# A 22-stage transformer kernel on one core: first weights by halves, deep layers written out, result stored in four parts

## The chip, the core and the metric

The kernel runs on one core of a Trainium2 chip. The metric is the device time of one execution in microseconds (us); the value quoted for the kernel is the median of three executions. Engines are named as the profile names them: PE (TensorE; PEld is its weight load), DVE (VectorE), ACT (ScalarE), POOL (GpSimd) and SP (SyncE, which only issues DMAs here). A name with a q behind it (SPq) is that engine's instruction queue.

## What is computed

The input is `x` of 16 batches x 128 tokens x 128 features, with a context of 16 x 120 x 96. Ten stages of three different blocks are followed by four equal deep layers of three stages, 22 stages in all. Each stage is `x = x + f(layernorm(x))`:

```
self attention   q, k, v = h @ wq, h @ wk, h @ wv          (16 heads of 64, or of 8 in the thin stages)
cross attention  q = h @ wq;  k, v = ctx @ wk, ctx @ wv
both             out = softmax(q k^T * scale) v;  x = x + out @ wo + bo
feed forward     x = x + gelu(h @ w1 + b1) @ w2 + b2       (gated: a * gelu(g) in stages 2 and 9)
order            self, cross, gated | thin self, ff, thin cross, ff | self, cross, gated | 4 x (self, cross, ff)
```

Everything is fp32. A projection is done in three passes over values split in a rounded high part and a low part (`hi@lo + lo@hi + hi@hi`), so weights and rows have to be split before PE can use them.

## The kernel before, in words

`x` stays in SBUF as `xs` for the whole kernel. A stage goes over the 16 batches in 8 groups of 2 (`GB = 2`, `NG = 8`). One group of attention has 8 quads of 4 heads; PE makes scores, ACT the exponentials, POOL multiplies them by the reciprocal sums, PE transposes them, ACT evacuates, PE weighs the values, DVE evacuates, PE projects out, DVE adds to `xs`. Groups overlap: group g projects q, k and v of group g+1, and the last group of a stage does so for the next stage. The order on every engine is written by hand; engines meet only at semaphores.

**Loops.** Within an attention stage, the first six groups are an inner loop of three rounds (`pe.Fori(0, NG // 2 - 1)`, L1262 on PE), and the last two are written out. `run_network` (L115 to L127) runs the ten front stages as straight code, then the first three deep layers as one outer loop of three rounds on every engine (L125; its body is three stages), then the fourth deep layer as straight code. Each round's last stage, the feed forward, already starts the attention of the next layer (`start_attention`), so the jump back lies between that start and the first `transpose_probs` (L1065) of the next layer.

**The start.** SP issues DMAs in this order: the first four batches of `x`, the norm parameters, all of wq, wk and wv of stage 0 (`load_attention`, L340), then `load_rest` (the other twelve batches, hidden biases, context, output biases) and wo. DVE takes the statistics of the first four batches, waits for all three weights (`w_loaded`), splits them in six parts (`split_part`, L700 and L702: a cast to `w_hi`, a subtraction to `w_lo`), normalises the first group (`normalise_rows`, L716), and takes and splits the transposed rows (`take_hT`: L738, L745, L747). PE then projects (`start_attention`), and DVE's `take_first_group` evacuates q and k (L784), takes row maxima (L774) and evacuates v (L790). Behind all of that, `statistics_of_rest` takes the statistics of groups 2 to 7 (L668, L675, L681) in one piece. POOL at that time makes the reciprocal deviations (L429, L432), adds the output bias (L439) once `params_loaded` is there, and normalises the probabilities (L451).

**Later weights** are split on POOL (L476, L478), one half matrix in each of the first six groups of a stage. They count in `w_hi_ready`, six to an attention.

**The end.** SP waits until DVE has counted all batches of the last stage in `y_taken`, then stores all of `xs` by one DMA of 1 MB (L395).

```python
    run_list(FRONT, deep_layer(0)[0])
    with eng.Fori(0, DEPTH3 - 1) as layer:
        run_list(deep_layer(layer), deep_layer(layer + 1)[0])
    run_list(deep_layer(DEPTH3 - 1), None)
```

## Time and profile before

| | us |
|---|---|
| three executions | 2872.44, 2877.57, 2879.52 |
| median | 2877.57 |
| the profiled execution | 2875.76 |
| its span, first to last instruction | 2873.9 |
| PE busy in the span | 2732.8 (95%) |
| DVE busy | 2190.7 (76%) |
| ACT busy | 2137.0 (74%) |
| POOL busy | 1338.7 (47%) |

Times inside the span count from its first instruction. The profiled execution took 1.9 us more than its span and lies 1.8 us under the median. A busy share says little of where an edit counts; the three places that this change touches (the first 50 us, the seams between deep layers, the last 6 us) have to be read row by row.

### The profile page before, as it was taken

To read this page: it belongs to the slowest core of one execution; us is meant where nothing else is said; L and a number is where in the kernel's file an instruction comes from. 1 tells how busy PE (TensorE), PEld (TensorE's weight loads), DVE (VectorE), ACT (ScalarE), POOL (GpSimd) and SP (SyncE) were. 2 spreads that over 40 slices of the span, in tenths; PEclk is the share of its full clock that TensorE was granted. 3 is DMA by queue.
4 is the path that set the end of the run, shared out by engine and by line. 5 is a ranking of instruction groups with operands and counts; after the bars stand their busy time and mean duration, and the time that the engine had idled before them with its cause. 6 is when DMAs were issued, how large, how long until landed. Compare 5 with 4: busy or idle time off the path is not lost.

```text
span 2873.9 us, 95300 instructions
## 1 busy us (share of the span) xinstructions
PE 2732.8 (95%) x33408; PEld 2531.7 (88%) x33408; DVE 2190.7 (76%) x5302; ACT 2137.0 (74%) x8462; POOL 1338.7 (47%) x1480
## 2 busy tenths in 40 slices
PE   6999998887889999999999989999999999999998
PEld 6999987776778999989999989999889999899998
DVE  7787866776667887867887778777777887778776
ACT  4887866666666888867888758887678788588885
POOL 3545465434434544555444435454344444344442
PEclk9999998897789999999999999999999999999999
DMA  4000000001000000000000100000000000000000
GB/s 113 0 4 2 1 1 12 0 1 38 17 10 13 16 15 1 19 16 2 22 9 1 27 10 0 23 9 18 9 10 22 10 0 19 16 1 1 2 0 16
DMA packets 39465, 36.38 MB, mean 13 GB/s; under 512 B 13008, under 2 KB 33744, under 8 KB 39088
## 3 DMA queue, kind: packets, MB, share of 16 engines
q1 hardware_dynamic: 39216, 33.14, 4.3%
q8 instruction: 146, 2.39, 0.3%
q14 instruction: 103, 0.84, 0.1%
HBM read 32.09 MB, written 1.05 MB: 12 GB/s over the span
## 4 chain that ended last, share of the span: by engine, by line
PE 83%; issue 6%; DVE 5%; POOL 2%; ACT 2%; DVEq 1%; DMA 1%; POOLq 0%; SPq 0%; ACTq 0%
PE score_ps L1050 14%; PE pT_both L1075 13%; PE pT_both L1021 9%; PE pT_both L1023 8%; PE pT_both L1022 8%; PE pT_both L1065 8%; PE pT_both L1087 7%; PE score_ps L1087 6%; PE score_ps L1021 3%; PE score_ps L1023 2%; PE score_ps L1022 2%; PE pT_both L1298 2%; POOL probs L451 2%; ACT probs L562 2%; PE pT_both L1017 1%
## 5 line engine op out<-in xcount | busy, mean ns | idle before, releaser
L451 POOL TENSOR_TENSOR probs<-probs,rinv 128x480 f32<-128x480 f32 (+1 forms) x896 | 895.1, 1016 | 1128.9 <-DVE rinv L779 1119.9
L562 ACT ACTIVATE probs<-score_ps,negmax 128x128 f32<-128x128 f32 (+1 forms) x3584 | 1243.1, 399 | 111.9 <-DVE negmax L774 105.5
L562 ACT ACTIVATION_READ_ACCUMULATOR probs<-score_ps,negmax 128x1 f32 x3584 | 871.6, 243 | 0.0
L774 DVE TENSOR_REDUCE negmax<-score_ps 128x4 f32<-128x480 f32 (+1 forms) x896 | 541.6, 665 | 258.3 <-PE score_ps L1050 257.1
L572 ACT ACTIVATE pT<-pT_both 128x1024 f32<-128x1024 f32 (+1 forms) x448 | 438.2, 1021 | 295.0 <-PE pT_both L1065 285.5
L1050 PE MATMUL score_ps<-qkT 64*128 64x120 f32 (+3 forms) x7168 | 470.1, 290 | 2.0 <-ACT qkT L549 1.6
L1050 PEld LDWEIGHTS score_ps<-qkT 64*128 64x128 f32 (+1 forms) x7168 | 435.7, 200 | 8.6 <-issue 4.5
L1075 PE MATMUL pT_both<-pT,v_sb 120*64 120x128 f32 (+3 forms) x7168 | 431.8, 289 | 2.1 <-ACT pT L572 2.1
L1075 PEld LDWEIGHTS pT_both<-pT,v_sb 120*64 120x64 f32 (+3 forms) x7168 | 369.2, 138 | 34.3 <-issue 4.6
L784 DVE TENSOR_SCALAR qkT<-pT_both 128x512 f32<-128x512 f32 (+1 forms) x526 | 352.9, 674 | 19.3 <-PE pT_both L1023 16.6
L1065 PE MATMUL pT_both<-ident,probs 64*120 64x64 f32 (+1 forms) x7168 | 281.2, 228 | 77.2 <-POOL probs L451 53.3
L1065 PEld LDWEIGHTS pT_both<-ident,probs 64*120 64x120 f32 (+1 forms) x7168 | 245.8, 139 | 112.8 <-issue 87.4
L1021 PE MATMUL pT_both<-h_lo,w_hi 128*128 128x256 f32 x963 | 287.3, 298 | 5.3 <-DVE outT L797 3.4
L797 DVE COPY outT<-pT_both 128x512 f32<-128x512 f32 (+1 forms) x448 | 271.5, 641 | 14.2 <-PE pT_both L1075 13.1
L1023 PE MATMUL pT_both<-h_hi,w_hi 128*128 128x256 f32 x963 | 273.6, 284 | 0.0
L1022 PE MATMUL pT_both<-h_hi,w_lo 128*128 128x256 f32 x963 | 273.1, 284 | 0.0
L1087 PEld LDWEIGHTS pT_both<-wo_sb,outT 128*128 128x128 f32 x1776 | 221.4, 196 | 15.5 <-issue 3.1
L1087 PE MATMUL pT_both<-wo_sb,outT 128*128 128x128 f32 x1776 | 223.5, 279 | 3.4 <-DVE outT L797 3.4
L716 DVE TENSOR_SCALAR xhat<-xs,mv,rstd 128x128 f32 (+1 forms) x352 | 206.4, 626 | 6.5 <-issue 5.0
L1021 PEld LDWEIGHTS pT_both<-h_lo,w_hi 128*128 128x128 f32 x963 | 185.6, 193 | 28.0 <-issue 19.8
L1087 PEld LDWEIGHTS score_ps<-wo_sb,outT 128*128 128x128 f32 x1552 | 188.3, 192 | 14.7 <-ACT probs L562 6.4
L439 POOL TENSOR_TENSOR xs<-xs,obias 128x256 f32<-128x256 f32 (+2 forms) x176 | 128.2, 731 | 156.5 <-DVE xhat L716 144.0
(79 smaller groups left out, 4900.8 us busy)
## 6 DMA issues: line engine op xcount, KB each, us to landing
w_raw<-L_xattn_w_qkv SPq DMA_DIRECT2D x12, 512.0 KB, 4.6
w_raw<-L_xattn_w_kv SPq DMA_DIRECT2D x8, 384.0 KB, 5.5
wo_sb<-L_xattn_w_sa_o SPq DMA_DIRECT2D x8, 256.0 KB
w_raw<-L_xattn_w_q SPq DMA_DIRECT2D x4, 512.0 KB, 3.8
wo_sb<-L_xattn_w_ca_o SPq DMA_DIRECT2D x8, 256.0 KB
obias<-out_biases SPq DMA_DIRECT2D x1, 1408.0 KB, 13.0
w_raw<-L_xattn_Wq SPq DMA_DIRECT2D x2, 512.0 KB, 4.2
wo_sb<-L_xattn_Wo SPq DMA_DIRECT2D x4, 256.0 KB
```

Source lines behind the costliest of these rows:

```text
L451: nc.gpsimd.tensor_tensor(p, p, r, ALU.mult).then_inc(probs_ready, 1)
L562: e = nc.scalar.activation(probs[:, q % 4, h, 0:keys], score_ps[q % 4][:, h, 0:keys], ACT.Exp, bias=negmax[:, q % 4, h:h + 1], accum_out=s ...
L572: nc.scalar.activation(dst, both[0:keys, :, :].rearrange("p half (n s) -> p half n s", s=64), ACT.Copy).then_inc(pT_ready, 2)
L774: nc.vector.tensor_reduce(negmax[:, q % 4, :], score_ps[q % 4][:, :, 0:keys], AX.X, ALU.max, negate=True).then_inc(negmax_ready, 1)
L784: nc.vector.tensor_scalar(qkT[:, c, 0:GN + GB * a.keys], bank[:, 0:GN + GB * a.keys], a.root_scale, None, ALU.mult).then_inc(dve_qk_ready, ...
L1021: nc.tensor.matmul(dst, l_hi, r_lo, start=True, stop=False)
L1022: nc.tensor.matmul(dst, l_lo, r_hi, start=False, stop=False)
L1023: return nc.tensor.matmul(dst, l_hi, r_hi, start=False, stop=True)
L1050: m = nc.tensor.matmul(score_ps[(2 * r + odd) % 4][:, h, 0:a.keys], qkT[lo:lo + a.space, c, i * S:(i + 1) * S], qkT[lo:lo + a.space, c, GN ...
L1065: m = nc.tensor.transpose(halves(both[:, half, :])[0:keys, odd, h, :], probs[rows, q % 4 + odd, h, 0:keys], ident[rows, rows])
L1075: m = nc.tensor.matmul(av_ps[q // 2 % 2][lo:lo + a.space, a.out_cols(h)], v_sb[0:a.keys, q // 4, c * 128 + lo:c * 128 + lo + a.space], pT[ ...
L1087: m = nc.tensor.matmul(bank[:, 0:D], outT[:, slot, c, :], wo_sb[:, a.slot, c, :], start=(c == 0), stop=(c == a.chunks - 1))
```

## The change

1. SP loads the first 512 columns of wq and of wk of stage 0 by DMAs of their own, on a new semaphore `first_w_loaded`; then the second halves, then wv, on `w_loaded`.
2. DVE waits only for the first halves before it splits them, with the first group's normalising between the two; it splits the second halves behind `take_hT`. POOL splits wv in two parts. PE waits for all parts only ahead of its first v projection.
3. `statistics_of_rest` is cut: groups 2 and 3 behind the evacuation of chunk 2 of q and k, group 4 behind that of chunk 4, groups 5 to 7 where all six were. DVE waits for `x_loaded` ahead of the first evacuation.
4. The outer loop over deep layers becomes a Python loop: all four layers are straight code.
5. The store is four DMAs, of 8, 4, 2 and 2 batches, each issued once its batches are final.

```diff
-    with eng.Fori(0, DEPTH3 - 1) as layer:
+    for layer in range(DEPTH3 - 1):
         run_list(deep_layer(layer), deep_layer(layer + 1)[0])
...
+            def load_first(a):
+
+                q, k, v, wo = attn_w[a.number]
+                for lo, done in ((0, first_w_loaded), (512, w_loaded)):
+                    for n, w in enumerate((q, k)):
+                        sp.dma_start(w_raw[:, n, lo:lo + 512], w[:, lo:lo + 512]).then_inc(done, 16)
+                sp.dma_start(w_raw[:, 2, :], v).then_inc(w_loaded, 16)
+                return wo, SLOT
...
-            sp.wait_ge(y_taken, B * STAGES + 1)
-            sp.dma_start(out.rearrange("b s d -> s b d"), xs[:, :, :]).then_inc(stored, 16)
-            sp.wait_ge(stored, 16)
+            tokens_out = out.rearrange("b s d -> s b d")
+            parts = ((0, 4 * GB), (4 * GB, 6 * GB), (6 * GB, 7 * GB), (7 * GB, B))
+            for lo, hi in parts:
+                sp.wait_ge(y_taken, B * (STAGES - 1) + hi + 1)
+                sp.dma_start(tokens_out[:, lo:hi, :], xs[:, lo:hi, :]).then_inc(stored, 16)
+            sp.wait_ge(stored, 16 * len(parts))
...
             inverse_deviation(0, 0)
+            pool.wait_ge(w_loaded, 16 * QKV_DMAS)
+            for part in range(FIRST_V_PARTS):
+                cols = slice(part * 512, part * 512 + 512)
+                nc.gpsimd.tensor_copy(w_hi[:, 0, 2, cols], w_raw[:, 2, cols]).then_inc(first_v_hi, 1)
+                pool.wait_ge(first_v_hi, part + 1)
+                nc.gpsimd.tensor_tensor(w_lo[:, 0, 2, cols], w_raw[:, 2, cols], w_hi[:, 0, 2, cols], ALU.subtract)\
+                    .then_inc(w_split, 1)
             pool.wait_ge(params_loaded, 48)
...
                 qk(2)
                 if stats is not None:
                     stats(NG - 2)
+                if between is not None:
+                    between((2, 3))
                 qk(4)
+                if between is not None:
+                    between((4,))
                 row_max(Q, 0, a.keys)
...
                 if between is not None:
-                    between()
+                    between((5, 6, 7))
...
             first = FRONT[0]
-            for part in range(W_PARTS):
-                split_part(first, part // 2, part % 2)
+            dve.wait_ge(first_w_loaded, 32)
+            split_first(0, 0)
             normalise_rows(0, 0, 0)
+            split_first(1, 0)
             take_hT(0, 0, 0)
+            dve.wait_ge(w_loaded, 16 * QKV_DMAS)
+            split_first(0, 1)
+            split_first(1, 1)
             normalise_rows(0, 1, 0)
-
-            def statistics_of_rest():
-
-                dve.wait_ge(x_loaded, 16)
-                for b in range(2 * GB, B, GB):
-                    statistics(b, b, GB).then_inc(stats_ready, 1)
+            dve.wait_ge(x_loaded, 16)
+
+            def statistics_of_rest(groups):
+
+                for g in groups:
+                    statistics(g * GB, g * GB, GB).then_inc(stats_ready, 1)
...
                 pe.wait_ge(hT_ready, a.stage * NG + 1)
-                pe.wait_ge(w_split, (a.number + 1) * W_PARTS)
+                if f is not None:
+                    pe.wait_ge(w_split, (a.number + 1) * W_PARTS)
...
                     dve_done(5)
+                    if f is None:
+                        pe.wait_ge(w_split, W_PARTS)
                     project_v(a, 0, 0, av_ps[1])
```

`split_first(matrix, half)` is `split_part` for the first stage with constant addresses and its own order (first halves of q and k, then second halves). The weights of POOL's later splits keep their order; their `w_hi_ready` count is two lower, since the v parts of stage 0 count in `first_v_hi`.

On DVE the start of the program stood like this before, from the branch into the block to the first row maxima (L700 and L702 are `split_part`, L716 is `normalise_rows`, L738 to L747 are `take_hT`, L784 evacuates q and k):

```order
L675 BN_AGGR mv_rows<-bnst 128x2 x2
L681 COPY mv<-mv_rows 128x4
L700 CAST w_hi<-w_raw 128x512
L702 TENSOR_TENSOR w_lo<-w_raw,w_hi 128x512
...
L716 TENSOR_SCALAR xhat<-xs,mv,rstd 128x128 x2
L738 TENSOR_SCALAR hT<-pT_both,norm_sb 128x256
L745 CAST h_hi<-hT 128x256
L747 TENSOR_TENSOR h_lo<-hT,h_hi 128x256
L716 TENSOR_SCALAR xhat<-xs,mv,rstd 128x128 x2
L784 TENSOR_SCALAR qkT<-pT_both 128x512 x3
L774 TENSOR_REDUCE negmax<-score_ps 128x4 x2
```

The same stretch of DVE now (L716 and L718 split, L733 normalises, L755 to L764 are `take_hT`, L801 evacuates, L692 to L705 are statistics):

```order
L716 CAST w_hi<-w_raw 128x512
L718 TENSOR_TENSOR w_lo<-w_raw,w_hi 128x512
L733 TENSOR_SCALAR xhat<-xs,mv,rstd 128x128 x2
L716 CAST w_hi<-w_raw 128x512
...
L764 TENSOR_TENSOR h_lo<-hT,h_hi 128x256
L716 CAST w_hi<-w_raw 128x512
...
L801 TENSOR_SCALAR qkT<-pT_both 128x512 x2
L692 BN_STATS bnst<-xs 128x6 x2
...
L801 TENSOR_SCALAR qkT<-pT_both 128x512
L692 BN_STATS bnst<-xs 128x6 x2
...
L791 TENSOR_REDUCE negmax<-score_ps 128x4 x2
```

Six splits stood ahead of the first xhat; now one does, one more ahead of hT, and two ahead of the first evacuation. Three groups of statistics stand among the evacuations, ahead of the first row maximum.

On PE the seam between two deep layers stood like this before, at the end of the outer loop's body and the start of what follows it (L1021 to L1023 are the last v projection, L125 is the outer loop, L1065 the transposes of probabilities):

```order
L1021 MATMUL pT_both<-w_lo,h_hi 128x512
L1022 MATMUL pT_both<-w_hi,h_lo 128x512
L1023 MATMUL pT_both<-w_hi,h_hi 128x512
L125 REGISTER_ALU
L125 COMPARE_AND_BRANCH
L1262 UNCONDITIONAL_BRANCH
L1262 ISA
L1155 REGISTER_ALU
L159 ISA
L1065 MATMUL pT_both<-ident,probs 128x64 x16
```

The same seam of PE now, which is there three times (behind each of the first three layers):

```order
L1046 MATMUL pT_both<-w_lo,h_hi 128x512
L1047 MATMUL pT_both<-w_hi,h_lo 128x512
L1048 MATMUL pT_both<-w_hi,h_hi 128x512
L1290 UNCONDITIONAL_BRANCH
L1290 ISA
L1183 REGISTER_ALU
L160 ISA
L1090 MATMUL pT_both<-ident,probs 128x64 x16
```

The branch back over the whole body is gone, and what follows the seam is what already followed it where the fourth layer begins. Nothing of the layers' own work is moved.

## Rows read from the trace of the kernel before

**Rows 1.** The page, part 1: busy time and share of each engine.
```profile
PE 2732.8 (95%) x33408; PEld 2531.7 (88%) x33408; DVE 2190.7 (76%) x5302; ACT 2137.0 (74%) x8462; POOL 1338.7 (47%) x1480
```

**Rows 2.** Timeline, 0 to 21 us: start, duration, engine, operation, [idle before it].
```profile
1.78 0.43 SPq L340 DMA_DIRECT2D w_raw<-L_xattn_sa_wq  x1
...
6.81 1.02 POOL L432 TENSOR_TENSOR rstd<-ve,half 128x4 f32<-128x4 f32 x1 [0.18 <-POOL ve L429]
...
9.40 0.43 DVE L700 CAST w_hi<-w_raw 128x512 fp32r<-128x512 f32 x1 [3.15 <-DMA w_raw<-L_xattn_sa_wv]
...
15.78 0.60 DVE L716 TENSOR_SCALAR xhat<-xs,mv,rstd 128x128 f32<-128x128 f32 x2
...
17.23 0.54 DVE L738 TENSOR_SCALAR hT<-pT_both,norm_sb 128x256 f32<-128x256 f32 x1 [0.85 <-PE pT_both L1017]
...
18.61 0.58 PE L1021 MATMUL pT_both<-h_lo,w_hi 128*128 128x256 f32 x1 [1.42 <-DVE h_lo L747]
...
20.30 0.69 DVE L784 TENSOR_SCALAR qkT<-pT_both 128x512 f32<-128x512 f32 x1 [1.23 <-PE pT_both L1023]
20.41 1.42 POOL L439 TENSOR_TENSOR xs<-xs,obias 128x256 f32<-128x256 f32 x2 [12.58 <-DMA obias<-out_biases]
```

**Rows 3.** DMA issues of the whole run: operation, count, size, us to landing.
```profile
out<-xs SPq DMA_DIRECT2D x1, 1024.0 KB, 5.1
...
w_raw<-L_xattn_sa_wq SPq DMA_DIRECT2D x1, 512.0 KB, 4.4
...
xs<-x SPq DMA_DIRECT2D x1, 256.0 KB, 2.9
...
norm_sb<-norms SPq DMA_DIRECT2D x1, 22.0 KB, 2.7
```

**Rows 4.** Lines 747, 476, 478: durations (ns) min/median/max over the whole run.
```profile
L747 DVE TENSOR_TENSOR h_lo<-hT,h_hi x176: 424/1132/1190, 18.1 to 2861.1; 128x256 fp32r<-128x256 f32 x176
...
L476 POOL CAST w_hi<-w_raw x78: 603/708/809, 43.7 to 2603.0; - x78
...
L478 POOL TENSOR_TENSOR w_lo<-w_raw,w_hi x78: 1260/1273/1290, 44.5 to 2604.0; - x78
```

**Rows 5.** Timeline, 26 to 46 us.
```profile
26.48 1.28 DVE L784 TENSOR_SCALAR qkT<-pT_both 128x512 f32<-128x512 f32 x2
...
35.40 0.47 DVE L668 BATCH_NORM_STATS2 bnst<-xs 128x6 f32<-128x128 f32 x2
...
42.14 2.48 DVE L774 TENSOR_REDUCE negmax<-score_ps 128x4 f32<-128x512 f32 x4
...
45.28 0.38 PE L1021 MATMUL pT_both<-h_lo,w_hi 128*128 128x256 f32 x1 [1.35 <-DVE outT L797]
```

**Rows 6.** PE's timeline: into stage 7, into layer 4, and back to layer 2.
```profile
888.00 2.04 PE L1050 MATMUL score_ps<-qkT 64*128 64x128 f32 x32
...
2489.37 1.43 PE L1065 MATMUL pT_both<-ident,probs 64*128 64x64 f32 x32 [2.01 <-DVE v_sb L790]
...
2490.55 3.48 PE L1050 MATMUL score_ps<-qkT 64*128 64x128 f32 x32
...
1692.67 0.55 PE L1065 MATMUL pT_both<-ident,probs 64*128 64x64 f32 x5 [4.74 <-issue]
1694.94 1.75 PE L1065 MATMUL pT_both<-ident,probs 64*128 64x64 f32 x27 [1.72 <-issue]
```

**Rows 7.** Line 797 in each deep layer's stretch: durations (ns), first and last start (us).
```profile
L797 DVE COPY outT<-pT_both x64: 675/678/691, 1300.6 to 1644.6; 128x512 f32<-128x512 f32 x64
...
L797 DVE COPY outT<-pT_both x64: 675/678/691, 1700.9 to 2044.5; 128x512 f32<-128x512 f32 x64
...
L797 DVE COPY outT<-pT_both x64: 677/677/691, 2100.3 to 2444.0; 128x512 f32<-128x512 f32 x64
...
L797 DVE COPY outT<-pT_both x64: 677/678/693, 2495.3 to 2839.4; 128x512 f32<-128x512 f32 x64
```

**Rows 8.** Windows: us, busy time of PE, PEld, DVE, ACT, POOL, granted clock, DMA.
```profile
442.00:840.00 398.00, 328.75 (x3978) 287.72 (x3979) 275.37 (x703) 263.35 (x1112) 179.62 (x198) 0.81 0.05 12
```

More of the change, by code:

```diff
@@ L36 @@
 W_PARTS = 6
+FIRST_V_PARTS = 2
 class Attention:
@@ L143, in next_attention @@
     if a.layer is not None:
-        return None if isinstance(a.layer, int) else Attention(a.stage + 2, a.number + 1, layer=a.layer + 1)
+        return None if a.layer == DEPTH3 - 1 else Attention(a.stage + 2, a.number + 1, layer=a.layer + 1)
     later = [s for s in FRONT if isinstance(s, Attention) and s.number == a.number + 1]
@@ L265, in build @@
         params_loaded = sem("params_loaded")
+        first_w_loaded = sem("first_w_loaded")
         w_loaded = sem("w_loaded")
+        first_v_hi = sem("first_v_hi")
         wo_loaded = [sem(f"wo{i}_loaded") for i in range(2)]
@@ L368, in load @@
                 if isinstance(stage, Attention):
-                    wo, width = load_attention(stage)
                     if stage is FRONT[0]:
+                        wo, width = load_first(stage)
                         load_rest()
+                    else:
+                        wo, width = load_attention(stage)
                     load_wo(stage, wo, width, wo_free_after(stage))
@@ L476, in split_part @@
                 nc.gpsimd.tensor_copy(hi, raw).then_inc(w_hi_ready, 1)
-                pool.wait_ge(w_hi_ready, a.number * W_PARTS + matrix * 2 + half + 1)
+                pool.wait_ge(w_hi_ready, a.number * W_PARTS - FIRST_V_PARTS + matrix * 2 + half + 1)
                 nc.gpsimd.tensor_tensor(lo, raw, hi, ALU.subtract).then_inc(w_split, 1)
@@ L686, in statistics, with split_first @@
                 return keep_moments(b, n, count)
-            def split_part(a, matrix, half):
-                hold(dve, w_loaded, (a.number + 1) * (16 * QKV_DMAS), dve_held)
-                n = a.number * W_PARTS + matrix * 2 + half
+            def split_first(matrix, half):
+                n = half * 2 + matrix
                 cols = slice(half * 512, half * 512 + 512)
-                def part(t):
-                    return t.rearrange("p a n -> p (a n)")
-                raw = part(w_raw[:, bass.ds(matrix, 1), cols])
-                hi = part(w_hi[:, a.slot, bass.ds(matrix, 1), cols])
-                lo = part(w_lo[:, a.slot, bass.ds(matrix, 1), cols])
-                nc.vector.tensor_copy(hi, raw).then_inc(w_hi_ready, 1)
+                nc.vector.tensor_copy(w_hi[:, 0, matrix, cols], w_raw[:, matrix, cols]).then_inc(w_hi_ready, 1)
                 dve.wait_ge(w_hi_ready, n + 1)
-                nc.vector.tensor_tensor(lo, raw, hi, ALU.subtract).then_inc(w_split, 1)
+                nc.vector.tensor_tensor(w_lo[:, 0, matrix, cols], w_raw[:, matrix, cols], w_hi[:, 0, matrix, cols],
+                                        ALU.subtract).then_inc(w_split, 1)
             def split_w1(f):
```

## The prediction

> **What bounds the kernel now.** I read the page first, then the timeline at the places that the change touches, then the table of DMA issues and the windows. PE is busy 95% of the span [rows 1], so only what lets PE start sooner, removes a wait of PE, or shortens what follows its last matmul is worth time. Elsewhere DVE, ACT and POOL work beside PE, and the change leaves them alone.
>
> At the start DVE waits 3.15 us, until 9.40, for wv, though its first use of a weight is of wq. Then it makes six splits in 15.78 - 9.40 = 6.38 us (1.06 each) before it normalises the first rows, and PE's first projection starts at 18.61 [rows 2].
>
> At the seam into layer 4, where straight code follows, PE waits 2.01 us for DVE's last copy of v. Where the loop jumps back it waits 4.74 us on "issue", that is for nothing that the trace records, makes 5 matmuls, and waits another 1.72 us [rows 6]. At the end, the store of 1 MB is issued when the last batch is added, and lands 5.1 us later [rows 3].
>
> The sum is made against the profiled execution: 2875.76, with a span of 2873.9. The median, 2877.57, lies 1.8 above it.
>
> **Part 1: the deep layers written out.** The clean measure is the distance between the first outT copies of successive layers (numbered 1 to 4). Layer 1 to 2: 1700.9 - 1300.6 = 400.3. Layer 2 to 3: 399.4. Layer 3 to 4, where the loop is left by falling through: 395.0 [rows 7]. So the two jumps back cost 5.3 + 4.4 = **9.7 us**, booked in full. That a layer's inside gains nothing is in the same rows: first to last outT copy is 344.0, 343.6 and 343.7 us in the looped layers, where addresses and waits come from registers, and 344.1 in layer 4, where they are constants [rows 7]. Ends of the term: 8 us, should each new seam cost 0.9 more than the one into layer 4; 12 us, should PE's clock stay up through the new seams. Behind the seam into layer 4 thirty-two score matmuls took 3.48 us, behind that into stage 7 only 2.04 [rows 6]; two such differences are 2.9 us.
>
> **Part 2: the start.** The first halves of q and k are 512 KB, issued where wq was, at 1.78; wq, of the same size, landed after 4.4 us [rows 2, 3], so both are there at about 6.2. DVE's first split runs about 6.4 to 7.5, inside its wait for the deviations: rstd is done at 6.81 + 1.02 = 7.83 [rows 2]. xhat runs 7.85 to 8.45, the second split to 9.5. That split covers PE's two transposes, since hT followed xhat's start by 17.23 - 15.78 = 1.45 us, and from hT's start to PE's first projection there were 18.61 - 17.23 = 1.38 [rows 2]: 10.9.
>
> Now POOL gets in the way. It starts to split wv when that lands, at about 9.3, and works two casts and two subtractions long, 2 x (0.6 + 1.27) = 3.8 us and a little between them [rows 4], until about 13.7. `h_lo` takes 424 ns at best and 1132 as a median, when it mostly falls beside POOL [rows 4], so 0.7 more: PE starts at **11.6**, 7.0 earlier than before. DVE then splits the second halves, 2.1 us, plus 0.9 for one of the two subtractions falling beside POOL (an estimate: h_lo's 0.7, a bit more for twice the columns), and normalises group 1, 0.6 [rows 2]. It is at the first evacuation at 15.3, for a chunk that PE has had ready since 11.6 + 1.69 = 13.3. That is 5.0 earlier than 20.30 [rows 2], not 7.0.
>
> From there the moved statistics count. A group costs (42.14 - 35.40)/6 = 1.1 us [rows 5]. Chunk 0 and chunk 2 are evacuated by 16.7, groups 2 and 3 take 2.2, chunk 4 takes 0.65, group 4 1.1, two row maxima 1.25 (half of the 2.48 for four), chunks 5 and 6 1.3: done at 23.2, against 26.48 + 1.28 = 27.76 [rows 5]. So **4.6 us** of the 7.0 are left, and PE waits a new 2 us, ahead of the first v projection, for chunk 5; queued behind that wait are scores, which ACT and DVE need next. What follows (maxima, exponentials, v) is the same chain as before. Behind it DVE has three groups of statistics instead of six, 3.3 us less. The row maxima at 42.14 then wait for scores and not for statistics, and PE's wait of 1.35 us for outT at 45.28 goes [rows 5]: **1.35 us** more. Late next is nothing on DVE; PE works on.
>
> Costed at nothing: two more DMA issues on SP, 0.43 each [rows 2], since the data before them keep the DMA engines busy; the wait for `x_loaded`, met long before 15.3; the output biases, which POOL has at 20.41 and adds in 1.42 [rows 2], done at about 22, ahead of the first reciprocal sum at 23.3. This cover is thin: biases that land 2 us later make POOL's first normalising late. wv has to be split for the first v projection, at about 22.5, and is at 13.7.
>
> The start gives 4.6 + 1.35 = **5.9 us**. Ends: 3.5, if PE's clock falls to 1.2 GHz in its new 2 us wait (the price of a low stretch is the 1.4 us of part 1) and POOL holds DVE by another us; 7.6, if POOL costs DVE nothing. A rule of the Trainium skill bears on this: "SBUF — State Buffer", section "Who interferes with whom", has DVE and POOL take turns on a shared pair of ports for whole instructions. Rows 4 agree that DVE pays, while POOL's 1260 to 1290 ns never vary, but show no DVE delay over 0.77 us. By the rule a DVE instruction could wait for a whole subtraction of POOL, 1.27 us, twice, and the start would give 4.9 instead of 5.9.
>
> **Part 3: the store.** The last part is 128 KB. Landing took 2.7 us for 22 KB and 2.9 for 256 KB, as loads [rows 3]; I take 2.8 between them, so 5.1 - 2.8 = **2.3 us**. The earlier parts are issued as their groups are done and move beside PE's work. Ends: 1.5 (stores slower than loads) and 3. The Trainium skill, "SBUF — State Buffer", section "The DMA setup-cost knee", speaks against small transfers, with a fixed 2 us or so for each plus bytes at 436 GB/s. Its estimate for the last part alone is 2.3 us, and the sum would be 0.5 better by it.
>
> **Sum.** 9.7 + 5.9 + 2.3 = 17.9. From the profiled 2875.76 that is 2857.9; from the median 2877.57 it is 2859.7. I say **2859**.
>
> **Rivals.**
> A. *The start gives little.* DVE ties the start together, and the change puts 3.3 us of statistics and 2.1 of splits ahead of the first row maximum. If POOL holds DVE through all of its 3.8 us and the clock is low after the new wait, the start gives 2, the sum 14, the time 2863. Against: while DVE takes these statistics POOL has nothing to do but wait for the biases.
> B. *The stall moves.* If the 4.74 + 1.72 us are not the jump's but the first fetch of the attention's code, the new seams keep most of them, part 1 gives 1 us, and the time is 2868.5. Against: the seam into layer 4 has that code in straight form and no such stall [rows 6].
> C. *Slower.* If straight code that runs for the first time has to be fetched at a jump's price of 6.5 us for each of the six stages of layers 2 and 3, that is 39 us against 17.9 saved: 2898. It decides from (17.9 + 8.6)/6 = 4.4 us a stage. Against: layer 1, first pass, took 344.0 us inside and layer 2, second pass, 343.6 [rows 7].
> D. *Phase.* In the thin stages PE's granted clock is 0.81 on average [rows 8]: it rises and falls with PE's waits, and a start 6 us earlier can shift where. The three executions differ by 7.1 us among themselves. This belongs to the range, not to the sign.
>
> **How the numbers follow.** Forecast, with its phase noise, 0.80; A 0.07; B 0.08; C 0.03; others 0.02. A measurement of this kernel tells 0.3%, 8.6 us, from no change. Faster by more (under 2868.9): the forecast, A and a quarter of B, 0.89. Same: the rest of B and half of the others, 0.07. Slower: C and the other half, 0.04. The ends of the terms add to 13 and 22.6, so 2855.0 to 2864.6 from the median; 2 us more each way for the scatter of a median gives 2853 to 2867 (rounded), with A inside.
>
> **What would show it.** Right: PE's first projection at 11 to 12 us; h_lo there about 1.1 us long; the first evacuation at about 15; the next group's maxima no longer behind statistics; 395 us between all four layers; the last store landing in 2.5 to 3 us. Wrong: an "issue" wait of PE over 1 us at the seam into layer 2 or 3 (B), or distances over 400 us (C).

## The result and the profile after

The changed kernel has a median of 2851.82 us (four executions, 2842.4 to 2853.97) against 2876.48 for the kernel before (four, 2872.44 to 2879.52): a ratio of 0.9906, 95% interval 0.9888 to 0.9924. It is faster, as forecast, by 25 us and not by 18; its median lies 1.2 us under the predicted range. The profiled execution took 2853.97, with a span of 2852.2.

The page's part 1 shows that nearly nothing of the work changed: PE is busy 1.5 us longer than in [rows 1], in a span that is 21.7 shorter.

```profile
PE 2734.3 (96%) x33408; PEld 2535.1 (89%) x33408; DVE 2186.9 (77%) x5298; ACT 2137.0 (75%) x8462; POOL 1343.6 (47%) x1484
```

**Start.** DVE's and POOL's timeline of the first 20 us, which answers to [rows 2]:

```profile
7.99 0.43 DVE L716 CAST w_hi<-w_raw 128x512 fp32r<-128x512 f32 x1 [1.66 <-DMA w_raw<-L_xattn_sa_wk]
8.45 0.69 DVE L718 TENSOR_TENSOR w_lo<-w_raw,w_hi 128x512 fp32r<-128x512 f32 x1
9.06 0.60 DVE L733 TENSOR_SCALAR xhat<-xs,mv,rstd 128x128 f32<-128x128 f32 x2
...
11.54 1.38 DVE L764 TENSOR_TENSOR h_lo<-hT,h_hi 128x256 fp32r<-128x256 f32 x1
12.85 0.83 DVE L716 CAST w_hi<-w_raw 128x512 fp32r<-128x512 f32 x1
13.71 1.65 DVE L718 TENSOR_TENSOR w_lo<-w_raw,w_hi 128x512 fp32r<-128x512 f32 x1
15.28 0.41 DVE L716 CAST w_hi<-w_raw 128x512 fp32r<-128x512 f32 x1
...
16.85 1.28 DVE L801 TENSOR_SCALAR qkT<-pT_both 128x512 f32<-128x512 f32 x2
```
```profile
10.69 0.61 POOL L551 CAST w_hi<-w_raw 128x512 fp32r<-128x512 f32 x1 [2.77 <-DMA w_raw<-L_xattn_sa_wv]
11.38 1.26 POOL L553 TENSOR_TENSOR w_lo<-w_raw,w_hi 128x512 fp32r<-128x512 f32 x1
12.58 0.81 POOL L551 CAST w_hi<-w_raw 128x512 fp32r<-128x512 f32 x1
13.47 1.33 POOL L553 TENSOR_TENSOR w_lo<-w_raw,w_hi 128x512 fp32r<-128x512 f32 x1
```

The half matrices are there at 7.95, not at 6.2: q's half landed 3.7 us after its issue at 1.78, k's half 5.7 after its issue at 2.25. While POOL splits v, DVE's subtraction of h takes 1.38 and not 0.43, its cast 0.83 and not 0.42, its subtraction 1.65 and not 0.69. PE's first projection starts at 12.98, DVE's first evacuation at 16.85 (predicted 11.6 and 15.3).

To follow a gain downstream I use a checkpoint: the moment when SP issues the load of the query weights of the stage behind the first attention. It was 180.79 before and is 176.74 now, so this execution's start gave 4.05 against the 5.9 of the prediction.

**Deep layers.** First and last outT copy of each, answering to [rows 7]:

```profile
L814 DVE COPY outT<-pT_both x64: 677/680/692, 1296.5 to 1640.6; 128x512 f32<-128x512 f32 x64
L814 DVE COPY outT<-pT_both x64: 677/681/692, 1690.3 to 2034.1; 128x512 f32<-128x512 f32 x64
L814 DVE COPY outT<-pT_both x64: 677/680/692, 2082.2 to 2426.1; 128x512 f32<-128x512 f32 x64
L814 DVE COPY outT<-pT_both x64: 675/681/692, 2476.6 to 2820.9; 128x512 f32<-128x512 f32 x64
```

The distances are 393.8, 391.9 and 394.4, where 400.3, 399.4 and 395.0 stood: 14.6 us, not 9.7. From first to last copy a layer takes 344 as before, so all of it lies between the last copy of one layer and the first of the next. PE's waits say what went and what came (waiting line, releaser: total us, times, longest). Before:

```profile
PE pT_both L1065 <- issue: 12.7, 6, 4.7
PE pT_both L1065 <- DVE v_sb L790: 10.7, 6, 2.3
PE score_ps L1021 <- DVE h_lo L747: 7.2, 15, 0.7
```

After:

```profile
PE pT_both L1090 <- DVE v_sb L807: 14.6, 8, 2.3
...
PE score_ps L1046 <- DVE h_lo L764: 3.3, 7, 0.8
...
PE pT_both L1090 <- issue: 0.4, 2, 0.2
```

The "issue" waits lose 12.3 us, and two waits for v, of 2.0 each, take their place: 8.4 net. The third row was not in my sum: waits for h_lo, 3.9 us less in the whole run. Between the first outT copies of layers 1 and 4 alone the three are 12.3 less, 4.0 more and 3.6 less (4.8 before, 1.2 now), which is 11.9 of the 14.6. The rest is PE's own work, which took 2.8 us less there (us, busy time of PE, PEld, DVE, ACT, POOL, granted clock, DMA), before and after:

```profile
1300.60:2495.30 1194.70, 1170.53 (x14454) 1093.12 (x14450) 935.77 (x2246) 913.15 (x3610) 550.50 (x600) 0.99 0.04 12
```
```profile
1296.50:2476.60 1180.10, 1167.77 (x14452) 1092.06 (x14449) 931.81 (x2246) 913.64 (x3614) 550.91 (x600) 1.00 0.05 12
```

The distance repeats. From the first outT copy of layer 1 to that of layer 4 it is 1193.6 to 1194.8 us in the three profiles that have the loop as before, and 1177.8 to 1182.1 in the seven that have the layers written out (the changed kernel, e1, e6 to e9, e12): 14.5 us on average. The seams themselves are these (PE's timeline, the seams into layers 2, 3 and 4):

```profile
1684.41 1.97 PE L1090 MATMUL pT_both<-ident,probs 64*128 64x64 f32 x32 [2.01 <-DVE v_sb L807]
1686.15 2.57 PE L1075 MATMUL score_ps<-qkT 64*128 64x128 f32 x32
...
2077.64 1.22 PE L1090 MATMUL pT_both<-ident,probs 64*128 64x64 f32 x32 [2.00 <-DVE v_sb L807]
2078.65 2.04 PE L1075 MATMUL score_ps<-qkT 64*128 64x128 f32 x32
...
2469.67 1.97 PE L1090 MATMUL pT_both<-ident,probs 64*128 64x64 f32 x32 [2.01 <-DVE v_sb L807]
2471.40 3.75 PE L1075 MATMUL score_ps<-qkT 64*128 64x128 f32 x32
```

After the same wait of 2.0 us the same 32 score matmuls take 2.57, 2.04 and 3.75 us, at a granted clock of 0.78, 1.00 and 0.50: the clock is at 1.2 GHz for some of them, for none, and for all.

**Store.** DMA issues, us to landing, answering to [rows 3]:

```profile
out<-xs SPq DMA_DIRECT2D x1, 512.0 KB, 3.2
out<-xs SPq DMA_DIRECT2D x1, 256.0 KB, 2.3
out<-xs SPq DMA_DIRECT2D x2, 128.0 KB, 1.8
```

The last 128 KB land after 1.8 us. From the last addition's start to the end of the span it was 2873.94 - 2868.01 = 5.93 us, and is 2852.2 - 2849.51 = 2.7: 3.2 us. It is 5.9 to 6.0 in all five profiles with the single store, and 2.7 in all nine with the four parts.

4.05 + 14.6 + 3.2 is 21.9, the difference of the spans (21.7). The stages between the checkpoint and the deep layers took 1119.8 us, as before.

### The profile page after: what moved, and what is told of

Its sections match the earlier page's. It is cut to its first block, busy times and chain, and to the rows that moved or that the text cites. A ratio compares the mean times of both kernels' runs of the same rounds, so it can differ in the third digit from the quotient of the medians.

```text
span 2852.2 us, 94051 instructions
## 1 busy us (share of the span) xinstructions
PE 2734.3 (96%) x33408; PEld 2535.1 (89%) x33408; DVE 2186.9 (77%) x5298; ACT 2137.0 (75%) x8462; POOL 1343.6 (47%) x1484
## 4 chain that ended last, share of the span: by engine, by line
PE 83%; issue 6%; DVE 5%; POOL 3%; ACT 2%; DMA 1%; DVEq 0%; SPq 0%; POOLq 0%; ACTq 0%
PE score_ps L1075 13%; PE pT_both L1100 13%; PE pT_both L1046 9%; PE pT_both L1048 8%; PE pT_both L1047 8%; PE pT_both L1090 8%; PE pT_both L1112 7%; PE score_ps L1112 6%; PE score_ps L1046 3%; PE score_ps L1048 2%; PE score_ps L1047 2%; PE pT_both L1326 2%; POOL probs L468 2%; ACT probs L586 1%; PE pT_both L1042 1%
## 5 line engine op out<-in xcount | busy, mean ns | idle before, releaser
L801 DVE TENSOR_SCALAR qkT<-pT_both 128x512 f32<-128x512 f32 (+1 forms) x526 | 353.1, 675 | 17.1 <-PE pT_both L1048 14.5
L1046 PEld LDWEIGHTS pT_both<-h_lo,w_hi 128*128 128x128 f32 x963 | 186.5, 194 | 26.8 <-issue 19.1
L733 DVE TENSOR_SCALAR xhat<-xs,mv,rstd 128x128 f32 (+1 forms) x352 | 206.0, 624 | 4.0 <-issue 2.8
L1112 PEld LDWEIGHTS score_ps<-wo_sb,outT 128*128 128x128 f32 x1552 | 189.2, 192 | 14.5 <-ACT probs L586 6.1
L456 POOL TENSOR_TENSOR xs<-xs,obias 128x256 f32 (+1 forms) x176 | 128.2, 730 | 145.4 <-DVE xhat L733 138.5
```

What stands on the lines that cost most here:

```text
L801: nc.vector.tensor_scalar(qkT[:, c, 0:GN + GB * a.keys], bank[:, 0:GN + GB * a.keys], a.root_scale, None, ALU.mult).then_inc(dve_qk_ready, ...
L1046: nc.tensor.matmul(dst, l_hi, r_lo, start=True, stop=False)
L1112: m = nc.tensor.matmul(bank[:, 0:D], outT[:, slot, c, :], wo_sb[:, a.slot, c, :], start=(c == 0), stop=(c == a.chunks - 1))
```

## The experiments

Each kernel was timed beside executions of the kernel before on the same chip; e1, e2, e4 and e5 share one group of them, e3 and e6 to e8 another, e9 to e12 a third. Where nothing else is said, an edit is made to the kernel before.

**e1, the deep layers written out, alone.**

```diff
-    with eng.Fori(0, DEPTH3 - 1) as layer:
+    for layer in range(DEPTH3 - 1):
```

> The kernel before with the outer loop over deep layers written out and nothing else. Theory 1 (the prediction's): only the two jumps back cost anything, 9.7 us, so the first outT copies of the four layers stand 395 us apart each and the time falls by 9 to 10 us. Theory 2 (from the changed kernel's trace, where they stood 393.8, 391.9 and 394.4 us apart): the jumps cost more than the layer 3 to 4 distance told, because that distance itself held a feed forward that waits on registers; the distances come out at 392 to 394.5, each feed forward with a following layer has its first and last hid 26.7 to 27.1 us apart instead of 28.1, and the time falls by 14 to 16 us. The start and the store are as before: 0.

Measured: 2861.55 (2861.2 to 2862.42), ratio 0.9959 (0.9945 to 0.9973). Distances 393.7, 392.0, 393.2, which is 15.8 less than before. The waits on "issue" are 0.4. The distances are those of theory 2, the median is 13.5 us under its group's 2875.06.

**e4, straight code, but the layer stays in a register.**

```diff
-    with eng.Fori(0, DEPTH3 - 1) as layer:
-        run_list(deep_layer(layer), deep_layer(layer + 1)[0])
+    for once in range(DEPTH3 - 1):
+        with eng.Fori(once, DEPTH3 - 1, DEPTH3 - 1) as layer:
+            run_list(deep_layer(layer), deep_layer(layer + 1)[0])
```

> The kernel before, with the body of the outer loop laid down three times, each copy run once, so that no jump back is taken. In the first two copies the layer number is still a register, in the third it is a constant. If the jump is one cost and the registers another (theory 2), PE's two issue waits at the seams into layers 2 and 3 are gone (2.0 us for DVE's copy of v stays), but layers 1 and 2 keep 28.1 us from first to last hid while layer 3 has 26.7 to 27.1; distances 394.5 to 396, 394.5 to 396, then 392 to 394.5; time 10 to 13 us under before. If registers cost nothing (theory 1), all three feed forwards measure alike. If the stall at the seams were a price of registers and not of the jump, it stays and the distances are 399 to 400.

Measured: 2864.14 (2854.25 to 2865.62), ratio 0.9958 (0.9943 to 0.9972). Distances 395.5, 393.4, 392.4: 13.4 less than before, 2.4 more than e1. From first to last hidden activation a feed forward takes 28.1, 27.6, 27.1 here, 26.8, 26.8, 26.7 in e1, and 28.1, 28.1, 28.2 before (25.1 in the last one everywhere, with no attention behind it). So some 2.5 us of e1's gain are constants in place of registers, and the rest goes with the jumps. The second copy, still on a register, took 27.6 and not the 28.1 that I expected.

**e5, the loop kept, with a hint for its jump back.**

```diff
-    with eng.Fori(0, DEPTH3 - 1) as layer:
+    with eng.bass.Fori(0, DEPTH3 - 1, engines=OrderedEngineSet([eng.engine]), hint_back_edge=True) as layer:
```

```profile
1687.08 0.34 PE L1066 MATMUL pT_both<-ident,probs 64*128 64x64 f32 x4 [2.16 <-DVE v_sb L791]
1688.24 1.76 PE L1066 MATMUL pT_both<-ident,probs 64*128 64x64 f32 x28 [0.83 <-issue]
```

With the hint PE waits for v, as at a seam in straight code, and then 0.83 for nothing recorded; before it was 4.74 and 1.72 [rows 6]. All "issue" waits fall from 12.7 to 2.2. The jump is still there and its stall mostly not, which points to the fetching of the code at its target, and not to the jump as such. The queues that move instructions say the same (queue: packets, MB, share). Before, while PE sat idle from 1687.9 to 1692.7:

```profile
q8 instruction: 2, 0.03, 3.1%
q14 instruction: 3, 0.02, 1.4%
```

With the hint, from 1684 to 1687, ahead of PE's first transposes at 1687.08:

```profile
q8 instruction: 1, 0.02, 2.2%
q14 instruction: 1, 0.01, 1.0%
```

In the wait of 0.83 that follows none of these packets moves. Which engine a packet was for is not recorded, so this supports the reading and does not close it. The median fell by 3.2 us only, where I expected 8 to 11 and the distances gave 6.2. The profiled execution was the fastest of the twelve, and its fourth layer took 345.7 us from first to last copy where 344.1 stood; whether the hint costs time elsewhere is open.

**e2, the store in four parts, alone.** The edit is that of the change.

> The kernel before with the store in four parts and nothing else. The prediction's step: 2.3 us less. The changed kernel's trace says 3.3 us: from the start of the last addition to the end of the span 5.9 before and 2.7 there, the last 128 KB landing in 1.8 us. A rival: the parts save nothing, because the earlier ones delay the last additions; then DVE's last four additions stand further apart than 3.43, 3.22 and 2.73 us.

Measured: 2872.31 (2860.23 to 2875.01), ratio 0.9991 (0.9981 to 1.0002): the time alone can't tell it from no change. The last 128 KB landed in 1.8, and the span ends 2.7 us after the start of the last addition, not 5.9. The rival is out: the last four additions stand 3.43, 3.22 and 2.73 us apart, as before.

**e3, the start alone.** Parts 1 to 3 of the change; the loop and the single store stay.

> The kernel before with the change's start and nothing else (loop and single store stay). In the changed kernel the store for the first attention's query weights was issued 4.05 us earlier than before, where the prediction had booked 5.9. Theory 1 (the start is worth what that checkpoint says, and the deep layers and the store add up beside it): same checkpoint at 176.7, deep layers 400, 399 and 395 apart, time about 2871, ratio 0.9985. Theory 2 (the start is worth its predicted 5.9, and something that came with the other parts took 2 back): checkpoint at 174.9 and about 2869. Milestones of theory 1: PE's first projection at 13.0, DVE's first outT copy of group 0 at 39.5.

Measured: 2864.97 (2854.15 to 2872.89), ratio 0.9961 (0.9946 to 0.9976). The median is faster than both theories said, though the profiled execution (2871.2) is what theory 1 gave. The deep layers stand 400.0, 399.0 and 394.6 apart, as expected; their feed forwards take 27.7, 27.7 and 27.6 where 28.1 stood, with the same loop, which is not explained. The checkpoint is at 174.44, 6.35 earlier than before, and 2.3 earlier than in the changed kernel, because the weights came earlier:

```profile
6.82 0.43 DVE L713 CAST w_hi<-w_raw 128x512 fp32r<-128x512 f32 x1 [0.67 <-DMA w_raw<-L_xattn_sa_wk]
...
10.38 1.38 DVE L761 TENSOR_TENSOR h_lo<-hT,h_hi 128x256 fp32r<-128x256 f32 x1
```

**e6, the changed kernel, POOL splits v after DVE has normalised group 1.**

```diff
             pool.wait_ge(w_loaded, 16 * QKV_DMAS)
+            pool.wait_ge(xhat_ready, 2)
```

> The changed kernel, with POOL's splitting of v held until DVE has normalised group 1, so that DVE's splits of q and k have no POOL work beside them. Theory 1 (the shared path to memory is what lengthened DVE's splits: h_lo 1.38, the third cast 0.83, the third subtraction 1.65): these fall to about 0.43, 0.42 and 0.70, PE's first projection starts at 12.0 instead of 12.98, DVE reaches its first evacuation 2.3 us earlier, and the first outT copy comes 1 to 2.3 us before 39.5; time 2850 to 2851. Theory 2 (DVE is held by something else, or POOL's work only shifts onto the next DVE instructions): the splits shorten but the first evacuation or the first outT copy moves by less than 0.5, time 2852. A loss of up to 1 us shows if v's split becomes the last thing that PE's first v projection, at 24.2, waits for.

Measured: 2849.7 (2844.64 to 2850.64), ratio 0.9907 (0.9893 to 0.9921). DVE's timeline:

```profile
8.32 0.61 DVE L734 TENSOR_SCALAR xhat<-xs,mv,rstd 128x128 f32<-128x128 f32 x2 [1.05 <-POOL rstd L449]
...
10.81 0.43 DVE L765 TENSOR_TENSOR h_lo<-hT,h_hi 128x256 fp32r<-128x256 f32 x1
11.15 0.42 DVE L717 CAST w_hi<-w_raw 128x512 fp32r<-128x512 f32 x1
11.61 0.69 DVE L719 TENSOR_TENSOR w_lo<-w_raw,w_hi 128x512 fp32r<-128x512 f32 x1
...
13.79 0.69 DVE L802 TENSOR_SCALAR qkT<-pT_both 128x512 f32<-128x512 f32 x1
```

The three long instructions are at 0.43, 0.42 and 0.69: theory 1. From xhat to the first evacuation DVE now takes 13.79 - 8.32 = 5.5 us, not 16.85 - 9.06 = 7.8, and to the first outT copy 28.95, not 30.46. The weights were there before 6.12 in this execution, and xhat waited for POOL's deviations. The checkpoint is at 173.51. Of DVE's 2.3 us, 1.5 are left at the first outT copy. In the time, the ratio can't tell this from the changed kernel.

**e7, the changed kernel, all statistics at the end again.**

```diff
-                if between is not None:
-                    between((2, 3))
...
-                if between is not None:
-                    between((4,))
...
-                    between((5, 6, 7))
+                    between((2, 3, 4, 5, 6, 7))
```

> The changed kernel, with all six groups of statistics of batches to come back where they were, behind the first group's copies, so that nothing of them lies ahead of the first row maxima. Theory 1 (moving them was right, as the prediction has it: 3.3 us of DVE's work ahead of the maxima are hidden by PE's projections, and 1.35 us of PE's wait for outT goes): the first row maximum comes about 2 us earlier than 22.31, bound by scores, but the wait of PE for the first outT copy is back, and the second group's maxima come 3.3 us later; the store for the query weights is issued 0.5 to 1.4 us later than 176.74, time 2852.5 to 2853.5. Theory 2 (they stand in DVE's way at the start, where DVE ties everything together): the checkpoint comes up to 2 us earlier, 2850 to 2851.

Measured: 2850.62 (2845.19 to 2856.6), ratio 0.9912 (0.99 to 0.9925); checkpoint 176.59. The first row maximum is at 20.68 instead of 22.31, but the first outT copy at 40.36 instead of 39.52. From xhat to checkpoint it is 167.48, and 167.68, 166.55, 166.62 and 167.01 in the four profiles that have the change's order. Where the statistics stand is worth some half a microsecond on average (167.48 against 166.97), less than these four differ among themselves, so it is not shown. What I had booked for it is in PE's waits for outT: 3.4 us in all, the longest 1.4, in the kernel before; 2.1 and 0.4 in the changed one; 3.1 and 1.1 here. The wait went as forecast, and little of it reached the checkpoint.

**e8, the changed kernel, whole matrices loaded, q on a semaphore of its own.**

```diff
-                for lo, done in ((0, first_w_loaded), (512, w_loaded)):
-                    for n, w in enumerate((q, k)):
-                        sp.dma_start(w_raw[:, n, lo:lo + 512], w[:, lo:lo + 512]).then_inc(done, 16)
+                for n, w in enumerate((q, k)):
+                    sp.dma_start(w_raw[:, n, :], w).then_inc(first_w_loaded if n else first_q_loaded, 16)
```

> The changed kernel, but q, k and v of the first attention are loaded as whole matrices (rows of 4 KB), q first with a semaphore of its own, then k, then v; DVE still splits first halves first. In the changed kernel the two first halves (rows of 2 KB, 512 KB together) landed at 7.95, where the prediction took 6.2 from a whole matrix of 512 KB. Theory 1 (short rows land late): q lands at about 6.2 and k at 7.9, so DVE's first split starts about 6.5, hidden by its wait for the deviations, and PE's first projection starts 1 to 1.3 us before 12.98; v lands at about 9.4, and time is 2850.5 to 2851.5. Theory 2 (bytes, not rows, decide: 512 KB need 6 us from the issue whichever way they are cut): q at about 7.5 and k at 9.3, PE's first projection no earlier than 12.9, 2852 to 2853.

Measured: 2849.97 (2843.95 to 2850.34), ratio 0.9906 (0.9892 to 0.992). The first cast starts at 6.43, as theory 1 has it, but e12 shows that the half matrices do that as well: it tells nothing of rows.

**e12, the changed kernel itself, once more.** No edit.

> The changed kernel itself, once more. Its first two half matrices landed at 7.95 in its profile; the same two loads landed at about 6.8 and 6.1 in the profiles of the two experiments that share its loads (the start alone, POOL after the normalising) and at 8.0 in that with the statistics at the end. Theory 1 (the landing differs from execution to execution by up to 2 us, and the 4.05 us that the start gave in the first profile hold a late landing): DVE's first cast starts anywhere from 6.1 to 8.1 and the checkpoint (the store for the first attention's query weights) follows it by 167.5 to 168.8. Theory 2 (it is the kernel's own): the first cast starts at 8.0 again and the checkpoint is at 176.7. Either way the time is 2850 to 2853.

Measured: 2845.53 (2839.56 to 2848.58), ratio 0.9904 (0.9885 to 0.9923). Theory 1 holds: the first cast starts at 6.43, not 7.99, and the checkpoint is at 174.55, 2.2 us earlier, with nothing changed. It is also below the time that I expected either way. Windows of the thin stages, in the first profile and in this one (us, busy time of PE, PEld, DVE, ACT, POOL, granted clock, DMA); the first:

```profile
437.00:654.00 217.00, 181.19 (x2160) 159.64 (x2158) 155.80 (x397) 144.42 (x595) 99.37 (x110) 0.83 0.03 4
654.00:878.00 224.00, 189.76 (x2184) 167.40 (x2185) 151.46 (x408) 141.52 (x587) 94.52 (x108) 0.81 0.08 21
```

e12:

```profile
434.00:648.00 214.00, 176.20 (x2160) 154.83 (x2160) 156.28 (x400) 145.58 (x602) 100.45 (x110) 0.86 0.03 4
648.00:869.00 221.00, 187.02 (x2188) 164.81 (x2189) 153.91 (x410) 142.60 (x591) 95.17 (x108) 0.82 0.08 21
```

The same 2160 matmuls take 5.0 us less in the first stretch, the next ones 2.7 less, at granted clocks of 0.86 for 0.83 and 0.82 for 0.81. In the whole run PE is busy 2725.5 us for the same 33408 matmuls, and not 2734.3. From the checkpoint to the end of this stretch it is 694.2 us instead of 701.7. That is 7.5 of the 8.2 us by which the two spans of one program differ; the start gave 2.2 more, and the deep layers took 2.0 back.

**e9, the changed kernel with the edits of e6 and e8.**

> The changed kernel with both edits of the start that looked good alone: whole matrices with q's own semaphore, and POOL's split of v after DVE has normalised group 1. If they add, DVE's first normalising is bound by POOL's deviations (about 8.0), PE's first projection starts 2.95 later, at 10.9 to 11.0, DVE's first evacuation 5.5 later at 13.4, the first outT copy at 37, and the checkpoint is at 173.2, 3.5 us before the changed kernel; time 2847 to 2849. If the landing of the first weights was just lucky in the experiments, it is 2849 to 2851.

Measured: 2849.81 (2840.72 to 2851.25), ratio 0.9912 (0.9892 to 0.9932). PE's first projection starts at 11.02 and the checkpoint is at 173.75, within 0.6 of what was expected; the time shows nothing of it.

**e10, the changed kernel, the loop inside each feed forward written out too.**

```diff
-                with dve.Fori(0, NG // 2 - 2) as p:
+                for p in range(NG // 2 - 2):
```

(the same on PE and POOL).

> The changed kernel, with the loop over pairs of groups inside every feed forward (two rounds) written out on POOL, DVE and PE, in all the stages; the attention's inner loop stays. In the kernel with layers on registers the first to last hidden activation of a deep feed forward took 28.1, with constants for the layer 26.8. Theory 1 (registers and addresses that DVE has to work out cost it time, and in the feed forward DVE has no idle time): the loop's own registers still cost, the distance falls to 25.5 to 26.5 and the time by 2 to 5 us (five deep feed forwards and those of the front). Theory 2 (the rest is the next attention's work, and the loop is free): 26.8 again, time 2852. A cost of new code per stage would show as longer distances, 27.5 or more.

Measured: 2842.46 (2835.86 to 2847.05), ratio 0.9894 (0.9872 to 0.9916). From first to last hidden activation it is 25.4, 25.4, 25.3 instead of 27.0, 26.8, 26.7. Theory 1 holds, a little beyond what I gave it. One round of DVE in the changed kernel's feed forward, inside the loop:

```profile
2048.68 0.25 DVE L699 BATCH_NORM_AGGREGATE mv_rows<-bnst 128x2 f32<-128x6 f32 x2
2049.16 0.17 DVE L705 COPY mv<-mv_rows 128x4 f32 x1 [0.24 <-DVE mv_rows L699]
...
2050.67 0.62 DVE L733 TENSOR_SCALAR xhat<-xs,mv,rstd 128x128 f32 x2
2051.27 0.42 DVE L775 TENSOR_TENSOR xs<-pT_both,xs 128x256 f32 x1
```

and one in its straight part:

```profile
2056.17 0.25 DVE L699 BATCH_NORM_AGGREGATE mv_rows<-bnst 128x2 f32<-128x6 f32 x2
2056.56 0.17 DVE L705 COPY mv<-mv_rows 128x4 f32<-128x4 f32 x1
...
2057.88 0.60 DVE L733 TENSOR_SCALAR xhat<-xs,mv,rstd 128x128 f32<-128x128 f32 x2
2058.39 0.42 DVE L775 TENSOR_TENSOR xs<-pT_both,xs 128x256 f32<-128x256 f32 x1
```

From the aggregation to the next addition it is 2.59 with register addresses and 2.22 with constants. In the kernel before, where the layer is in a register too, such rounds also held waits on "issue" of 0.52, 0.57 and 0.25.

**e11, e9 and e10 together.**

> The two experiments beside this one together: start with whole matrices and POOL behind, feed forward written out. If they are independent the gains add: with the larger values 2843 to 2846, ratio 0.989; otherwise no better than the better of the two. The phase of PE's clock in the thin stages moves this by 2.5 us either way.

Measured: 2841.8 (2832.74 to 2845.91), ratio 0.9893 (0.9872 to 0.9914). It has the lowest median of all, but its interval overlaps that of the changed kernel on the same chip (0.9885 to 0.9923), so by the times alone a version better than the change is likely and not shown.

**One fit over all of them.** Each execution has a span and a mean granted clock. A straight line through 133 executions (48 of the kernel before), with one level for each kernel and one slope for all, has a slope of 1.9 us per 0.001 of clock and leaves a scatter of 1.9 us. The slope is not the same everywhere: in the three groups of the kernel before, taken alone, it is 2.0, 1.0 and 2.3. At a clock of 0.970 for all, the spans are:

| kernel | at clock 0.970 | less than before | its own mean clock |
|---|---|---|---|
| before | 2872.0 | | 0.9698 |
| e1, layers | 2861.0 | 11.0 ± 0.9 | 0.9706 |
| e4, layers on registers | 2863.6 | 8.4 ± 0.8 | 0.9717 |
| e5, loop with hint | 2870.2 | 1.8 ± 0.6 | 0.9703 |
| e3, start | 2864.0 | 8.0 ± 0.7 | 0.9709 |
| e2, store | 2869.9 | 2.1 ± 0.6 | 0.9701 |
| changed, first four | 2851.1 | 21.0 ± 1.0 | 0.9715 |
| changed, e12 | 2849.8 | 22.2 ± 0.9 | 0.9735 |
| e10, feed forward | 2842.1 | 29.9 ± 0.9 | 0.9710 |

(± is one standard error.) The parts add up: 11.0 + 8.0 + 2.1 = 21.1. On top of it the changed kernel ran at a higher clock: 0.9727 as the mean of its ten executions, 0.0029 above the kernel before, or 5.5 us by this slope; for the four executions of the result it is 0.9715, or 3.3 us.

The fit does not tell how much of the higher clock is the edit's own doing. Measured in the traces at their own places, the parts are 14.5 (layers), 6.25 (start, see below) and 3.3 (store), together 24.0, and not 21.1. For the layers a reason is likely: between their first outT copies PE is busy 1170.4 to 1170.5 us in the three profiles with the loop, at a granted clock of 0.99, and 1165.5 to 1169.8 in the seven without, at 0.99 or 1.00. So the edit itself shortens PE's work there by some 3 us, and a line on the clock takes that for scatter.

Seen this way e10 is 8 us ahead of the changed kernel, where the medians of one chip say 3. The traces side with the fit: between the deep layers' first outT copies e10 and e11 take 1175 us, 5 less than the 1180 of the kernels with the change's layers on average, and from the checkpoint to the deep layers 1115.1 and 1114.8 against some 1119, though profiles of the same code scatter there by 10 us.

## Why the prediction was wrong by its size

**What failed is the term of part 1**, 9.7 us for the layers, and in it the sentence "That a layer's inside gains nothing is in the same rows". It measured 14.6 in the first pair of profiles, 15.8 in e1 and 14.5 on average, beyond the term's own upper end of 12. The median lies 1.2 us under the range; this term alone is 4.9 off. The three places together gave 24.0 against 17.9, and the medians differ by 24.7, so little is left that the places do not hold.

**Part 1, layers: right mechanism, too small a term.** The 9.7 came from distances measured against 395.0. I had measured a layer's inside from first to last outT copy, which leaves the feed forward out, and the 395.0 of layer 3 to 4 held a feed forward driven by registers itself. DVE waits little for others there (1.7 us for PE between 2047 and 2066, before), so what registers cost it reaches PE, as waits for h_lo (7.2 us before, 3.3 after): the three feed forwards took 28.1, 28.1 and 28.2 and now take 27.0, 26.8 and 26.7, 3.9 us less. e4 and e10 show it from both sides: with the layer kept in a register they stay longer (28.1, 27.6, 27.1), written out further they fall to 25.4. The jumps were sized well: 12.3 us of "issue" waits gone against two new waits of 2.0 for v. The other 2.8 us are PE's shorter busy time, 1167.8 for 1170.5; one seam of three now passes at 2.4 GHz, where [rows 6] had 3.48 us for its score matmuls and this one has 2.04. That part varies: it is 0.7 in e12, whose distances add to 1182.1.

**Rival D, the clock: a range of ±2 us for a median was too small.** This is argued from the fit and from e12, and no experiment changed the clock alone. One program moves by more: the changed kernel's ten executions run from 2839.56 to 2853.97, along with their clocks, and from the checkpoint to the deep layers the same code took 1112 to 1123 us in twelve profiles. The profiled execution, 2853.97, lies inside the range. The range was also laid from 2877.57, the median of three executions; the three later groups of the kernel before have medians of 2874.1 to 2875.1, some 3 us lower. In part this is luck of single executions, and it could have gone the other way.

**Part 2, start: the sum was nearly right, its pieces were not.** In the first profile it gave 4.05, and I took that for a miss until e3 and e12. The checkpoint comes at 176.74, 174.44, 174.55 and 174.91 in the four profiles with the change's start, on average 175.16, and at 180.79 to 182.05, on average 181.41, in the five with the start of before: 6.25 against the predicted 5.9. Several pieces were off. The landing: "at about 6.2" was right in two of the six profiles that load halves (first cast at 6.12 and 6.43); in the others the cast started at 6.82, 6.83, 7.99 and 8.04. I had taken wq's 4.4 us for both halves; q's half landed some 3.7 us after its issue, at about 5.5, and k's half, issued second, decides, which landed 5.7 us after its issue in the first profile and 4.2 in e12. The contention: I took 0.7 + 0.9; it was (1.38 - 0.43) + (0.83 - 0.42) + (1.65 - 0.69) = 2.3, and 2.7 in e12, where a cast of 0.42 took 1.50. The Trainium skill's rule in "SBUF — State Buffer", section "Who interferes with whom", that each waits for whole instructions of the other, put the start at 4.9, with 1 us more of delay than my 1.6: its size of the delay is the better one, though the start as a whole came out nearer to my 5.9. POOL pays as well, 1.33 and 1.60 for its 1.26. From its first evacuation to the end of chunks 5 and 6 DVE took 7.9 us, as forecast, and PE's new wait for chunk 5 was 1.6 where I had 2. The output biases were added by 23.0 and not by 22, still ahead of the first reciprocal sum at 24.7. And the statistics: moving them gave at most some 0.5 us at the checkpoint (e7, within the scatter), not 1.35. The fit's 8.0 for the start is 1.7 more than the checkpoints show; where that lies is open.

**Part 3, store: right mechanism, 1 us too small.** Predicted 2.3, with an upper end of 3; 3.2 in the first pair of profiles and 3.3 over all, 2.1 ± 0.6 by the fit over the executions of e2. The price of a small transfer, 2.8, was too high, since it came from loads: 1.8 measured. The Trainium skill's page "SBUF — State Buffer", section "The DMA setup-cost knee", estimates 2.3 for it, nearer, and still above the trace.

**The rivals.** A (start gives little): no, even the first profile has 4.05 and not 2. B (the stall moves): no, "issue" waits are 0.4 in all. C (first pass of straight code is slow): no; inside, layers take 344 as before, and e10, with more such code, is no slower.

**What I had given as signs.** PE's first projection at 11 to 12: 12.98 in the first profile, 11.18 in e12. h_lo of 1.1 us: 1.38, and 0.71 in e12. First evacuation at 15: 16.85. The next group's maxima behind scores and not statistics: yes, with waits of 0.87 and 0.42 for scores. 395 between all layers: 391.9 to 394.4. Last store landing in 2.5 to 3: 1.8.

## What to carry to other kernels

A distance used as a reference has to be free of the thing that is removed: check each piece of it, not only the longest. In a stage where DVE waits little for others, a loop costs what its register addresses cost DVE, 1.4 to 1.6 us for two rounds here; a jump back over a long body cost PE some 4 us more than the wait that is there anyway, which a hint mostly took away. Before a part is judged by one profile, look whether the same program repeats the landing of its first transfer and the granted clock. Measure each part at its own place in every profile that has it: the layers and the store repeated within 4.3 and 0.1 us, where whole executions of one program differed by 14. A fit of span on clock narrows that scatter, but books on the clock what the edit itself does to the clock.

## What the runs showed of the hardware

- One program, two profiles: the first 512 KB of weights, issued at 1.78 and 2.25, let DVE start at 6.43 or at 7.99. q's half took 3.7 us both times, k's half 4.2 or 5.7.
- DVE beside POOL on memory: a cast of 0.42 us took up to 1.50, a subtraction of 0.69 up to 1.65; POOL's subtraction of 1.26 up to 1.60, and its deviations (1.02 alone) 1.36 beside a subtraction of DVE in e6.
- A jump back over the layer's body: 4.74 + 1.72 us of PE in which nothing is recorded, and 4.44 + 1.45 at the second one; with a hint ahead of it, 0.83 behind the usual wait for v.
- A store of 128 KB landed in 1.8 us, 256 KB in 2.3, 512 KB in 3.2 and 1 MB in 5.1.
- In the last group's ten executions of the kernel before, the first five have clocks of 0.968 or 0.969 and times of 2876.14 to 2878.46, the other five clocks of 0.971 to 0.974 and times of 2864.61 to 2872.05, with nothing changed.
